# Graph layer: one gather in each 21st unit of edges collected row by row by SyncE, other transfers issued by ScalarE, registers loaded a batch ahead

### What is the reference?

```python
xn = _layernorm(x)
h = (xn @ W).reshape(N, 8, 32)
a1 = (h * attn_l).sum(-1); a2 = (h * attn_r).sum(-1)
e = leaky_relu(a1[src] + a2[dst], 0.2)
ex = exp(e - segment_max(e, dst)[dst])
alpha = ex / segment_sum(ex, dst)[dst]
out = segment_sum(h[src] * alpha[:, :, None], dst)     # the change acts here
x = x + out + bias + mix(xn)                           # q2, k2 normalized, kv = k2^T v, v + q2 kv
x = x + ffn(_layernorm(x))                             # two experts of eight, then layer norm
```

### What does the change do?

One unit in every 21 (19 units of 403) has its fourth group collected by SyncE: it loads the 128 row numbers into registers, 16 at a time, issues 128 transfers of one row each into a new buffer `spare`, and moves that buffer with one transfer into the ring slot when GpSimd has begun the unit. GpSimd issues three gathers for such a unit, and waits for the spare rows before it says that the unit is in. The destination loads, the mix loads and the mix stores are issued by ScalarE. VectorE loads the slot and tile registers of batch b + 1 in batch b, after its one-hot matrices. Some semaphores of the first pass are merged (left out here).

```diff
@@ -68,7 +68,9 @@
 FC = F // P
 TOP = 2
 CAPACITY = float(math.ceil(N * 1.25 / NE))
-ANNOUNCE = G
+SPARE = 21
+SG = G - 1
+SR = 16
 SLOPE = 0.2
 LN_EPS = 1e-5
 EPS_DIV = 1e-7
@@ -153,6 +155,7 @@
 
         t_tab = sb("t_tab", [97, (NB + 2) * PR], I32)
         t_free, t_a2c, t_prog, t_src = (t_tab[32 * k:32 * k + 1, :] for k in range(4))
+        spare_i = t_free[:, KS:KS + P]
         zb = a2c[:, 0:R3 * 3 * TB * H].rearrange("p (q k n) -> p q k n", q=R3, k=3)
         zs = sb("zs", [P, TB, AW])
         pcol = sb("pcol", [P, 1])
@@ -185,6 +188,7 @@
         small = sb("small", [P, 32])
         amax = sb("amax", [P, 4, 2 * H])
         seg_i = sb("seg_i", [P, 1], I32)
+        spare = sb("spare", [P, TW])
         flag = sb("flag", [1, 1], I32)
 
         b2w = kvw[:, 0, :]
@@ -345,6 +345,9 @@
 
         gathered = sems("gathered", RU)
         units_in = sem("units_in")
+        spare_idx = sem("spare_idx")
+        spare_rows = sems("spare_rows", 2)
+        spare_in = sem("spare_in")
         unit_begun = sem("unit_begun")
         hot_ready = sem("hot_ready")
         dst_kept = sem("dst_kept")
@@ -482,6 +485,14 @@
                 eng.wait_ge(h_stored[p], 16 * ((NT - 1 - p) // A1 + 1))
 
 
+        spares = list(range(SPARE, U, SPARE))
+
+        def load_dst(eng, b, q):
+
+            eng.dma_start(hotT[q].rearrange("p j e -> p (j e)"),
+                         dst_d[bass.ds(b * SB, SB)].rearrange("s e -> (s e)").unsqueeze(0).to_broadcast([P, SB * EG])
+                         ).then_inc(dst_in[q], 16)
+
         @block.sync
         def _(sp):
 
@@ -502,12 +513,6 @@
             sp.dma_start(g_src[0:U + 1 - UF * P, UF, :], src[UF * P:U + 1, :]).then_inc(src_loaded, 16)
 
 
-            def load_dst(b, q):
-
-                sp.dma_start(hotT[q].rearrange("p j e -> p (j e)"),
-                             dst_d[bass.ds(b * SB, SB)].rearrange("s e -> (s e)").unsqueeze(0).to_broadcast([P, SB * EG])
-                             ).then_inc(dst_in[q], 16)
-
             def tile(t, p, n):
                 sp.wait_ge(h_kept, t + 1)
                 sp.dma_start(h_tab[t * P:(t + 1) * P, :], h_a[p][:, 0:TW]).then_inc(h_stored[p], 16)
@@ -516,41 +521,38 @@
                     sp.dma_start(dst_d.rearrange("(c p) e -> p c e", p=P), b_dst).then_inc(dst_stored, 16)
                 if t == T_CONVERT + 8:
                     sp.wait_ge(dst_stored, 16)
-                    load_dst(0, 0)
+                    load_dst(sp, 0, 0)
             first_pass(tile)
             sp.wait_ge(c_ready, 1)
-            load_dst(1, 1)
-            load_dst(2, 2)
-
-            def store_q2t(t):
-                sp.dma_start(q2t_d[bass.ds(t, 1)].rearrange("o p c -> p (o c)"),
-                             q2t_c.rearrange("p k n -> p (k n)")).then_inc(q2t_stored, 16)
-
-            def store_xnt(t):
-                sp.dma_start(xnt_d[bass.ds(t, 1)].rearrange("o p c -> p (o c)"),
-                             xnt_c.rearrange("p k n -> p (k n)")).then_inc(xnt_stored, 16)
-
-            def batch(i, q, side, first):
-                b = i * R3 + q
-                if b + R3 < NB:
-                    sp.wait_ge(a2c_picked, b + 1)
-                    load_dst(b + R3, q)
-                if side in ("qk", "kv") and q == 1:
-                    sp.wait_ge(qx_kept, i + 1)
-                    if side == "qk":
-                        store_xnt(i)
-                    if i > 0:
-                        store_q2t(i - 1)
-                if side == "mix" or (side == "mix_end" and q == 0):
-                    t = (i - B_FIRST) * R3 + q
-                    if first and q == 0:
-                        sp.wait_ge(q2t_stored, 16 * NT)
-                        sp.wait_ge(xnt_stored, 16 * NT)
-                        sp.wait_ge(qx_turned, NT + 1)
-                    wait(sp, mix_made, t - R3 + 1)
-                    sp.dma_start(mix_in[q][0], xnt_d[bass.ds(t, 1)].rearrange("o p c -> p (o c)")).then_inc(mix_loaded[q], 16)
-                    sp.dma_start(mix_in[q][1], q2t_d[bass.ds(t, 1)].rearrange("o p c -> p (o c)")).then_inc(mix_loaded[q], 16)
-            phases(sp, batch)
+            load_dst(sp, 1, 1)
+            load_dst(sp, 2, 2)
+
+            def load_index(k):
+
+                u = spares[k]
+                sp.dma_start(spare_i, src[u:u + 1, SG * P:G * P]).then_inc(spare_idx, 16)
+
+            def rows_of(k):
+
+                u, r = spares[k], spares[k] % RU
+                sp.wait_ge(spare_idx, 16 * (k + 1))
+                wait(sp, spare_in, 16 * k)
+                for c in range(0, P, SR):
+                    _, node = nc.values_load_multi_w_load_instructions(
+                        spare_i[0:1, c:c + SR], engines=[mybir.EngineType.SP], min_val=0, max_val=N - 1,
+                        skip_runtime_bounds_check_because="source nodes are rows of the table")
+                    for j, n in enumerate(node):
+                        sp.dma_start(spare[c + j:c + j + 1, :], h_tab[bass.ds(n, 1), :]).then_inc(spare_rows[k % 2], 16)
+                if k + 1 < len(spares):
+                    load_index(k + 1)
+                sp.wait_ge(spare_rows[k % 2], 16 * P * (k // 2 + 1))
+                sp.wait_ge(unit_begun, u - RU + 1)
+                sp.dma_start(work[:, (r * G + SG) * TW:(r * G + G) * TW], spare[:]).then_inc(spare_in, 16)
+
+            all_stored(sp)
+            load_index(0)
+            for k in range(len(spares)):
+                rows_of(k)
             for q in range(R3):
                 sp.wait_ge(dst_in[q], 16 * ((NB - 1 - q) // R3 + 1))
 
@@ -663,7 +665,10 @@
 
             def announce(u):
 
-                pool.wait_ge(gathered[u % RU], 16 * G * (u // RU + 1))
+                less = sum(w <= u and w % RU == u % RU for w in spares)
+                pool.wait_ge(gathered[u % RU], 16 * (G * (u // RU + 1) - less))
+                if u in spares:
+                    pool.wait_ge(spare_in, 16 * (spares.index(u) + 1))
                 pool.sem_inc(units_in, 1)
 
             def unit(u):
@@ -806,6 +809,18 @@
                 b = i * R3 + q
                 begin = isinstance(i, int) and i == 0
                 last = isinstance(i, int) and i == IT
+                if b + R3 < NB:
+                    act.wait_ge(a2c_picked, b + 1)
+                    load_dst(act, b + R3, q)
+                if side == "mix" or (side == "mix_end" and q == 0):
+                    t = (i - B_FIRST) * R3 + q
+                    if first and q == 0:
+                        act.wait_ge(q2t_stored, 16 * NT)
+                        act.wait_ge(xnt_stored, 16 * NT)
+                        act.wait_ge(qx_turned, NT + 1)
+                    wait(act, mix_made, t - R3 + 1)
+                    act.dma_start(mix_in[q][0], xnt_d[bass.ds(t, 1)].rearrange("o p c -> p (o c)")).then_inc(mix_loaded[q], 16)
+                    act.dma_start(mix_in[q][1], q2t_d[bass.ds(t, 1)].rearrange("o p c -> p (o c)")).then_inc(mix_loaded[q], 16)
 
                 if side == "qk" and not begin or side == "kv":
                     if q == 0:
@@ -818,6 +833,14 @@
                     nc.scalar.activation(k2[:], bank[5][:, C:2 * C], ACT.Square, accum_out=qs[:, 1:2]).then_inc(q2_squared, 1)
                 if not last:
                     weights(b + 1, (q + 1) % R3)
+                if side in ("qk", "kv") and q == 1:
+                    act.wait_ge(qx_kept, i + 1)
+                    if side == "qk":
+                        act.dma_start(xnt_d[i:i + 1].rearrange("o p c -> p (o c)"),
+                                      xnt_c.rearrange("p k n -> p (k n)")).then_inc(xnt_stored, 16)
+                    if i > 0:
+                        act.dma_start(q2t_d[i - 1:i].rearrange("o p c -> p (o c)"),
+                                      q2t_c.rearrange("p k n -> p (k n)")).then_inc(q2t_stored, 16)
                 if b + 2 < NB:
                     transposed(b + 2, (q + 2) % R3, i + 1 if q < 1 else i + 2)
                 if b == VAR_AT[1]:
@@ -1554,8 +1573,10 @@
                 v.tensor_scalar(z[0], z[2], 0.0, None, ALU.min).then_inc(u_ready, 1)
 
             _, slots = program(-1)
-            state = [slots]
             exponents(0, 0, slots)
+            ts, after = program(0)
+            state = [slots, ts]
+            ahead = [after, None]
             a3 = acc[:].rearrange("p (t w) -> p t w", w=TW)
 
             def pairs(a, e):
@@ -1595,8 +1616,7 @@
                 b = i * R3 + q
                 last = isinstance(i, int) and i == IT
                 begin = b == 0
-                slots = state[0]
-                ts, state[0] = program(b)
+                slots, ts = state
 
                 def scale(s):
 
@@ -1622,6 +1642,7 @@
                 if not last:
                     scale(1)
                     one_hots(b + 1)
+                    ahead[1], after = program(b + 1)
                 if side == "mix" and first and q == 0:
 
                     dve.wait_ge(kvw_made, 1)
@@ -1633,7 +1654,7 @@
```

(32 more changed lines are left out.)

### What did one profiled run look like?

The page is one execution under the profiler, slowest core; times in us unless marked ns, Lnnn a source line. Parts: engine busy times, 40 slices in busy tenths (PEclk is TensorE's granted clock), DMA queues, the critical chain, the costliest instruction groups (busy, mean ns, idle before and its releaser), DMA issues.

```text
span 3226.3 us, 32726 instructions
## 1 busy us (share of the span) xinstructions
PE 2049.7 (64%) x8717; PEld 1473.8 (46%) x8717; DVE 1664.9 (52%) x3557; ACT 967.1 (30%) x2085; POOL 1577.9 (49%) x1713
## 2 busy tenths in 40 slices
PE   8465565656666656665565655665665545689998
PEld 6344343434444444443443443543454433357776
DVE  5455554555545555554545455554554556653344
ACT  5222222232222223232322232221222233443332
POOL 4655555555555555555555555545555555500000
PEclk9787777777777777887777777777777777789999
DMA  6443334434443444443433434444444433310000
GB/s 212 116 114 106 108 111 113 111 103 111 112 111 108 112 113 117 116 110 107 110 107 108 111 104 127 118 116 120 113 123 117 110 102 102 91 30 20 20 15 26
DMA packets 164182, 330.66 MB, mean 102 GB/s; under 512 B 35700, under 2 KB 82394, under 8 KB 164014
## 3 DMA queue, kind: packets, MB, share of 16 engines
q0 software_dynamic: 78144, 220.11, 25.4%
q1 hardware_dynamic: 84418, 108.26, 11.3%
q10 hardware_dynamic: 1452, 0.38, 0.1%
HBM read 302.21 MB, written 26.39 MB: 102 GB/s over the span
## 4 chain that ended last, share of the span: by engine, by line
another core or an unknown queue 28%; PE 26%; DVE 20%; issue 15%; ACT 6%; DVEq 4%; DMA 0%; SPq 0%; ACTq 0%; POOL 0%; POOLq 0%
PE bank L1141 9%; PE bank L1203 5%; DVE work L1440 5%; PE bank L1193 4%; DVE work L1606 3%; DVE acc L1614 3%; DVE zs L1547 2%; DVEq L1541 2%; ACT work L775 2%; ACT work L773 2%; DVEq L1528 2%; PE bank L954 1%; DVE a2c L1549 1%; PE bank L1083 1%
## 5 line engine op out<-in xcount | busy, mean ns | idle before, releaser
L678 POOL DMA_INDIRECT work<-h_tab,cols x1612 | 1525.4, 946 | 1209.0 <-DVE work L1606 718.8
L1141 PE MATMUL bank<-work 128*128 128x264 f32 x3608 | 1123.9, 468 | 96.8 <-DVE work L1606 75.1
L1141 PEld LDWEIGHTS bank<-work 128*128 128x128 f32 x3608 | 817.2, 234 | 301.8 <-DVE work L1606 86.1
L1606 DVE TENSOR_TENSOR work<-work,bank 128x1024 f32<-128x1024 f32 x451 | 548.2, 1216 | 117.3 <-issue 108.4
L1017 PE MATMUL bank<-a2p,work 128*128 x1808 | 97.1, 198 | 725.1 <-ACT work L775 656.2
L1614 DVE TENSOR_TENSOR acc<-bank,acc 128x264 f32 x451 | 193.9, 430 | 547.2 <-remote 430.4
L781 ACT ACTIVATE bank<-a2c 128x64 f32<-128x64 f32 x226 | 51.5, 228 | 1375.0 <-DVE a2c L1554 913.6
L1017 PEld LDWEIGHTS bank<-a2p,work 128*128 128x128 bf16 x1808 | 80.2, 105 | 813.2 <-issue 806.7
L1547 DVE TENSOR_REDUCE zs<-bank 128x128 f32<-128x384 f32 x226 | 124.8, 552 | 554.1 <-remote 525.6
L1440 DVE TENSOR_TENSOR work<-bank,cols 128x1024 f32<-128x1024 f32 x226 | 275.4, 1219 | 0.0
L775 ACT ACTIVATE work<-work,ones 128x1024 bf16<-128x1024 bf16 x226 | 259.5, 1148 | 7.4
(11 more groups left out here) (295 smaller groups left out, 2027.7 us busy)
## 6 DMA issues: line engine op xcount, KB each, us to landing
work<-dst_d SPq DMA_DIRECT2D x226, 256.0 KB
work<-h_tab,cols POOLq DMA_INDIRECT x1612
h_tab<-acc SPq DMA_DIRECT2D x49, 132.0 KB, 2.7
xnt_d<-qx_c SPq DMA_DIRECT2D x49, 128.0 KB
q2t_d<-qx_c SPq DMA_DIRECT2D x49, 128.0 KB
out<-wqkv SPq DMA_DIRECT2D x15, 384.0 KB, 2.5
X<-x SPq DMA_DIRECT2D x5, 1024.0 KB, 11.0
qx_c<-xnt_d SPq DMA_DIRECT2D x17, 128.0 KB
```

The lines of the kernel that those rows point to most:

```text
L678: nc.gpsimd.indirect_dma_start(out=work[:, (r * G + g) * TW:(r * G + g + 1) * TW], out_offset=None, in_=h_tab, in_offset=bass.IndirectOffs ...
L1141: ins = mm(bank[MB[n % len(MB)]][:, 0:TW], hot[b % HQ][:, s * G + g, :], M[n % MS][:, g, :], start=(g == 0), stop=(g == G - 1))
L1606: v.tensor_tensor(m, a, ex, ALU.mult).then_inc(msg_ready, 1)
```

### What were the times without the change?

| | before |
|---|---|
| median of 3 runs | 3223.46 us (3211.0 to 3228.91) |
| profiled execution, its own time and its span | 3228.04 us, 3226.3 us |
| busy: TensorE, VectorE, ScalarE, GpSimd | 2049.7 (64%), 1664.9 (52%), 967.1 (30%), 1577.9 (49%) us |
| queue of the gathers, share of 16 engines' span | 78144 packets, 220.11 MB, 25.4% |
| queue of SyncE | 84418 packets, 108.26 MB, 11.3% |
| granted TensorE clock, mean | 0.793 |
| chain that ended last: other core or unknown queue, PE, DVE, issue, ACT | 28%, 26%, 20%, 15%, 6% |

### What did the forecast say?

In the edge loop GpSimd and VectorE were taken to pace each other, neither being the bound alone. The terms -12 (gathers) - 28 (registers) + 5 (ScalarE's issues) + 5 (small transfers) = -30 us gave 3193 us, range 3140 to 3245.

### What happened to the run time?

Change in run time: +0.77%.

The changed kernel took 3249.13 us (median of 13 runs, 3234.3 to 3259.18), the kernel before 3226.42 us (13 runs). The ratio is 1.0077 with a 95% interval of 1.0057 to 1.0096: slower by 0.8%, where 30 us (0.9%) faster was forecast. The profiled execution took 3244.73 us, its span is 3243.0 us.

What follows compares the result with a forecast made beforehand.

Steps and rivals of the forecast that it cites:

- The registers: Before VectorE's scaling in the edge loop: loading registers a batch ahead takes a quarter to a third of 108 us off, 28 us.
- ScalarE's transfers: In ScalarE's queue: issuing destination loads (72 us) and the mix's transfers ahead of waits was charged as 5 us of loss.
- The small transfers: Beside GpSimd's gathers in the edge loop: 2432 small transfers by SyncE cost perhaps 5 us.
- SyncE's time for a unit's rows: In SyncE's queue: 128 rows at about 0.32 us plus register loads take 41 to 80 us of roughly 142, arriving in time.
- a row that costs SyncE over 1 us: Rival, in SyncE's row collection: units come late, time about 3270 us; chance 0.17 for any slowdown over 0.5%.
- The 19 gathers: In GpSimd's edge loop: taking away 19 of 1612 gathers saves 24 us at most, counted as 12 us.

### Why was the prediction wrong?

The forecast was 3193 us, 30 us faster; the change made the kernel 0.8% slower, 3249.13 us against 3226.42 us. The main cause is SyncE's row collection. With it alone taken out of the change, on one chip, the kernel took 3229.7 us against 3284.36 us with it: it costs 54.7 us. Without it the rest of the change is 1.2 to 1.7% faster than the kernel before (ratios 0.9876 and 0.9835 on two chips).

- **The registers, forecast at 28 us of gain: right in kind and about in size.** With the early registers alone the kernel took 3245.48 us against 3282.39 us, 37 us less, a ratio of 0.9875 (0.9835 to 0.9916). VectorE's wait before its scaling had been 108.4 us of issue, and went.
- **ScalarE's transfers, charged 5 us: right within the noise.** With these transfers alone moved to ScalarE the ratio was 0.9997 (0.9971 to 1.0023). The Trainium skill, "DMA: Bandwidth & Descriptors", section "Issuing engines are not separate DMA queues", has it that transfers issued by whichever engine run on the same DMA engines, and that only issue time is saved by spreading them. The runs agree: moving 223 destination loads and the mix's transfers from one queue to another changed nothing.
- **The small transfers, "perhaps 5 us": this is the step that failed.** The forecast took the 2432 one-row transfers beside the gathers to cost next to nothing, and named no row for it. Transfers of the same number, from fixed rows, that no other engine waited for cost 32.0 us (3261.71 against 3229.7 us), and the same bytes in 19 transfers instead of 2432 were 33 us cheaper than that on another chip (3198.03 against 3231.44 us). The whole collection cost 54.7 us. What is slowed are the others: GpSimd's idle time grew by 26.8 us with the fixed rows and by 86.0 us with the whole collection, at unchanged time for a gather (0.95 us). The Trainium skill, "DMA: Bandwidth & Descriptors", section "Rules for kernel authors", advises to join many small transfers into one, since under 64 KB mostly overhead is paid. The 33 us between the kernels with fixed rows and with one block show such a price here.
- **SyncE's time for a unit's rows, forecast at 41 to 80 us: missed.** It had been put at about 0.32 us a row, the issue time of SyncE's large destination loads. It was 119 to 147 us in the profile of the change, of the 142 us that 21 units last. A row took 0.65 us in a stretch in which GpSimd was idle and up to 2.0 us within a run of its gathers. The forecast had named a rival, a row that costs SyncE over 1 us so that units come late. A row did cost that while the gathers ran (1.3 us in the mean). But late rows weren't the bulk: only two units of 19 had their last row issued more than a microsecond late, the worst held GpSimd for 10.8 us, and with all gathers left to GpSimd and the rows collected beside them for no other engine the kernel took 81 us more than without the rows (3311.78 against 3230.65 us, on one chip).
- **The 19 gathers, forecast at 12 us of gain: not shown.** In the profile of the change the gathers took 18 us less, and GpSimd's wait for VectorE's scaling rose by 38 us. No run took the gathers away without putting rows in their place, so what they are worth stays open.

Of the 54.7 us, 32.0 us are the transfers. The other 22.7 us are a net sum: SyncE's register loads and address instructions, the scattered rows, the transfers into the ring slots and the late rows, less the gain from the 19 gathers; no run separates them. Through what the transfers delay the others isn't settled either, and it isn't told apart whether their issue, their number or their spread over the DMA engines does it. The traces show where it comes out: ScalarE's wait for TensorE's transposed tiles grew from 208.4 to 350.3 us and VectorE's wait before the mix's add from 11.1 to 74.0 us between the kernel without the rows and the whole change. What holds TensorE's semaphores back they don't show.

### What carries over to other kernels?

A spare engine queue isn't free capacity: price a transfer that is put there by what it takes while the gathers run (here 1.3 us a row in the mean, against 0.41 us at the median without them), and by what it makes the others wait for, not by its own issue time in a quiet stretch. If a change has independent parts, forecast and try them one by one; here a gain of 1.2 to 1.7% was hidden under a loss of 1.6%. Rows that must be collected singly are better left to the engine that gathers 128 of them in 1.25 us than spread over 128 transfers of 0.4 to 2 us.

### What did the hardware show?

- SyncE's instructions slow down while GpSimd gathers. Over the profile of the kernel after, successive rows lie 0.41 us apart at the median (about 0.5 us in the mean) when GpSimd is idle throughout, and 1.3 us in the mean when it gathers throughout; single register and address instructions of 0.03 to 0.04 us are then recorded with 0.70 us, or with next to nothing behind such a one. With fixed rows, without register work, 128 rows took 52 to 76 us (58 and 59 us at the median of two profiles), with it 106 to 156 us (125 to 131 us at the median of three).
- Updates of TensorE's semaphores can come up to 17 us after the recorded, modelled end of the matmuls, while gathers run, and then several at once: in the kernel before the picks that ended at 1488.25 us were told of at 1503.19 us, and two groups of sums within 0.2 us of that.
- A one-row transfer is two packets: the SyncE queue of the fixed rows has 28984 - 24082 = 4902 packets more than without them, 2 x 2432 rows and 2 x 19 index loads. The Trainium skill, "DMA: Bandwidth & Descriptors", section "Why a DMA increments its semaphore by 16 and not by 1", says that a transfer from SyncE's queue is told of by one notice for each DMA engine it uses, and that the issuing sequencer writes the rest of the 16 itself, at once. The packets agree with one engine for a row, if one of the two is the notice; the 15 other increments would then be SyncE's, which no row of these traces shows.
- The same kernel took 3222 to 3282 us on different chips, and the gain of the change without the row collection differed less, 1.7 and 1.2%.
